# Table stores issued by ScalarE two behind its copies, head batches alone on SyncE, products announced by twos

## What was changed

ScalarE issues the table's stores itself: ahead of the copies of store n it waits for the copies of store n - 2 and issues that one; the last two follow its last copies. SyncE issues w_full, then the head's batches, each as soon as its gathers have landed. TensorE increments the semaphore s_pz only at every second product of the table; `told` holds the count at which each job is known to be done.

```diff
--- before.py
+++ after.py
@@ -23,6 +23,7 @@
 NRB = NZB + 3
 ZT = 2
 NZS = 8
+STORE_LATE = 2
 NY = 36
 NOH = 20
 NFP = 5
@@ -376,6 +377,9 @@
                         jobs += [("m", c - METAS_AT, part) for part in range(meta_parts(c - METAS_AT))]
         jobs += [("r", n) for n in range(NEPI)]
         at = {job: n for n, job in enumerate(jobs)}
+
+        announced = [job[0] != "z" or job[1] % 2 == 1 for job in jobs]
+        told = {job: sum(announced[:n]) + 1 for n, job in enumerate(jobs)}
         nth = {}
         def dve_takes(job):
             return job[0] == "z" and job[2] >= DVE_FROM and job[2] % (BANK // P) > 0 and job[1] % 2 == 1
@@ -429,9 +433,6 @@
         zview = table[:, :].rearrange("(n r) f -> n (r f)", r=R)
 
 
-        def head_due(n):
-            return max(0, min(NHB, int((62 + 3.05 * n / 2 - 34) / (1.28 * HB))))
-
         def store_filled(e, n):
 
             t, h = STORES[n]
@@ -520,19 +521,9 @@
                 e.dma_start(hd[b, :, :], ring[:, b % NRING, :, :].rearrange("p i f -> p (i f)")).then_inc(s_hst[b % NRING], 16)
 
 
-            stored = 0
-            for n, (t, h) in enumerate(STORES):
-                if n == 0:
-                    e.wait_ge(s_wcopy, 2 * F // CLS)
-                    e.dma_start(wd[:, :], wcopy.rearrange("p r f -> p (r f)")).then_inc(s_wd, 16)
-                while stored < head_due(n):
-                    store_head(stored)
-                    stored += 1
-                store_filled(e, n)
-                rows = LAST if t == NT - 1 else P
-                e.dma_start(zview[t * P:t * P + rows, h * ZT * BANK:(h + 1) * ZT * BANK],
-                            zst[0:rows, n % NZS, :, :].rearrange("p k n -> p (k n)")).then_inc(s_zst[n % NZS], 16)
-            for b in range(stored, NHB):
+            e.wait_ge(s_wcopy, 2 * F // CLS)
+            e.dma_start(wd[:, :], wcopy.rearrange("p r f -> p (r f)")).then_inc(s_wd, 16)
+            for b in range(NHB):
                 store_head(b)
             flag = fast_path_flag(e)
             with e.If(flag < 1):
@@ -675,7 +666,7 @@
                     e.dma_start(cols[h * F:(h + 1) * F, k:k + 1], v.rearrange("(f a) -> f a", a=1)).then_inc(s_cols, 16)
 
             def take(job, to, frm):
-                e.wait_ge(s_pz, at[job] + 1)
+                e.wait_ge(s_pz, told[job])
                 e.activation(to, frm, ACT.Copy).then_inc(s_ez, 1)
 
             def square(c):
@@ -692,7 +683,7 @@
 
                 kind, *c = splits[n]
                 b = bank_of(splits[n])
-                e.wait_ge(s_pz, at[splits[n]] + 1)
+                e.wait_ge(s_pz, told[splits[n]])
                 if kind == "resw":
                     to, frm = wp[:, 0, R, :], b[:, 0:F]
                 elif kind == "w":
@@ -714,11 +705,20 @@
                 e.wait_ge(s_rem, n + 1)
                 e.activation(xp[F:P, c, 0, 0:w], rem[F:P, n % 2, 0:w], ACT.Copy).then_inc(s_p2, 1)
 
+            def store(n):
+                t, h = STORES[n]
+                rows = LAST if t == NT - 1 else P
+                store_filled(e, n)
+                e.dma_start(zview[t * P:t * P + rows, h * ZT * BANK:(h + 1) * ZT * BANK],
+                            zst[0:rows, n % NZS, :, :].rearrange("p k n -> p (k n)")).then_inc(s_zst[n % NZS], 16)
+
             def products(tiles):
 
                 for n in range(tiles[0] * NST, (tiles[-1] + 1) * NST):
                     t, h = STORES[n]
                     rows = LAST if t == NT - 1 else P
+                    if n >= STORE_LATE:
+                        store(n - STORE_LATE)
                     if n == NZS - HALF * F // (ZT * BANK):
                         e.wait_ge(s_wd, 16)
                     if n >= NZS:
@@ -748,10 +748,12 @@
                         second_part(c)
                         products(tiles_of(c - 1)[2:])
             products(tiles_of(NCH - 1))
+            for n in range(len(STORES) - STORE_LATE, len(STORES)):
+                store(n)
             e.wait_ge(s_cols, 16 * 8)
             for n in range(NEPI):
                 w = epi_width[n]
-                e.wait_ge(s_pz, at["r", n] + 1)
+                e.wait_ge(s_pz, told["r", n])
                 e.activation(res[:, n, 0:w], bank_of(("r", n))[:, 0:w], ACT.Relu, bias=cols[:, 1:2]).then_inc(s_ez, 1)
 
             flag = fast_path_flag(e)
@@ -870,7 +872,7 @@
                 t0, t1 = c * BANK // P, min((c + 1) * BANK // P, NT)
                 e.wait_ge(s_ln, math.ceil(t1 / LNT))
                 if c >= 2:
-                    e.wait_ge(s_pz, at["x", c - 2] + 1)
+                    e.wait_ge(s_pz, told["x", c - 2])
                 e.tensor_tensor(xdup[:, c % 2, 0:t1 - t0, :, :],
                                 xr[:, t0:t1, :].unsqueeze(2).broadcast_to([P, t1 - t0, 2, F]),
                                 xfac[:, t0:t1].unsqueeze(2).unsqueeze(3).broadcast_to([P, t1 - t0, 2, F]),
@@ -989,7 +991,7 @@
                 what = METAS[n]
                 parts = [("m", n, k) for k in range(meta_parts(n))]
                 b = [bank_of(job) for job in parts]
-                e.wait_ge(s_pz, at[parts[-1]] + 1)
+                e.wait_ge(s_pz, told[parts[-1]])
                 if what == "hstats":
                     stats_of_head(b)
                 elif what == "zstats":
@@ -1290,8 +1292,10 @@
                 if c == 0 and n0 == 0:
                     e.wait_ge(s_xo, ch + 1)
                     e.wait_ge(s_p2, X0 + ch + 1)
-                three_parts(b, lambda px, pw: xp[:, ch, px, n0:n0 + P],
-                            lambda px, pw: wp[:, pw, c * CLS:(c + 1) * CLS, :].rearrange("p r f -> p (r f)")).then_inc(s_pz, 1)
+                last = three_parts(b, lambda px, pw: xp[:, ch, px, n0:n0 + P],
+                                   lambda px, pw: wp[:, pw, c * CLS:(c + 1) * CLS, :].rearrange("p r f -> p (r f)"))
+                if c % 2 == 1:
+                    last.then_inc(s_pz, 1)
 
             def residual(c):
                 b = bank(("r", c))
```

## What the kernel has to compute

```python
h = relu(layernorm(x))                     # x: 12500 x 64
W = einsum('rb,bio->rio', comp, basis)     # 64 relations, 64 x 64 each
msg = h[src] * norm                        # 200000 edges, dst sorted ascending
s = segment_sum(msg, etype * N + dst).reshape(R, N, -1)
y = relu(einsum('rni,rio->no', s, W) + bias) + relu(h @ res_w.T + res_b)
out = x + batchnorm(y) * gamma + beta      # over the nodes
```

## Baseline

| | before |
|---|---|
| median of three runs | 1972.31 us (1970.96 to 1972.58) |
| profiled execution, its own time | 1973.76 us |
| span of the profiled execution | 1971.8 us |
| busy: TensorE, VectorE, ScalarE, GpSimd | 81%, 53%, 51%, 75% |
| first table store issued / last one | 66.2 us / 660.0 us |
| chain that ended last | GpSimd 30% of the span (the table's gathers), issue 10% |
| GpSimd idle in the table's gathers | 312.3 us, of it 309.2 between one issue and the next |
| ScalarE idle for a landed store, in its copies | 118.6 us and 55.0 us (two groups of banks) |

### Profiler output for the unedited kernel

How to read it: one execution, slowest core, us unless ns; L and a number is a source line. 1 busy time by engine, 2 the same in 40 slices (tenths; PEclk the granted TensorE clock), 3 DMA queues, 4 the chain that set the end, 5 groups by cost and what they waited for, 6 DMA issues and landing times. The chain is left out here.

```text
span 1971.8 us, 29491 instructions
## 1 busy us (share of the span) xinstructions
PE 1600.7 (81%) x6571; PEld 815.3 (41%) x6571; DVE 1044.6 (53%) x3400; ACT 996.5 (51%) x2898; POOL 1477.9 (75%) x1567
## 2 busy tenths in 40 slices
PE   4799999999989847788788889988989999746445
PEld 4344344444334335555554554543434444222223
DVE  5532354544444147777766774764856747324332
ACT  3787555555545487776765763654735635000001
POOL 7777777777777777777777777777777777777774
PEclk9999999999999655555557557568576586856556
DMA  9799999999999722222221221211211211122112
GB/s 175 284 396 399 398 396 398 400 394 395 399 398 397 243 54 52 49 55 50 49 49 38 49 54 33 49 44 32 54 39 39 48 33 38 33 64 50 27 26 81
DMA packets 148577, 308.68 MB, mean 157 GB/s; under 512 B 52012, under 2 KB 52295, under 8 KB 148078
## 3 DMA queue, kind: packets, MB, share of 16 engines
q1 hardware_dynamic: 84242, 233.16, 30.8%
q0 software_dynamic: 49568, 50.86, 12.2%
q10 hardware_dynamic: 14588, 22.76, 4.2%
HBM read 80.28 MB, written 226.35 MB: 156 GB/s over the span
## 5 line engine op out<-in xcount | busy, mean ns | idle before, releaser
L642 POOL DMA_INDIRECT shared<-z_table,idx_all x1021 | 969.5, 950 | 312.3 <-issue 309.2
L614 POOL DMA_INDIRECT acc<-in_x,idx_all x520 | 495.5, 953 | 158.5 <-issue 158.5
L788 ACT ACTIVATE res<-res,hw 128x64 f32<-128x64 f32 x1056 | 357.0, 426 | 183.9 <-DVE hw L1191 183.9
L1144 DVE TENSOR_SCALAR shared<-iota,rel_all,wgt_all 128x36 f32<-128x36 f32 (+9 forms) x1035 | 309.5, 330 | 202.7 <-PE zps L1415 83.3
L1283 PE MATMUL zps<-wp,res 128*128 128x512 bf16 x1395 | 327.9, 381 | 16.3 <-DVE zst L1019 7.2
L679 ACT ACTIVATE zst<-zps 128x512 f32<-128x512 f32 (+1 forms) x332 | 190.4, 597 | 136.6 <-DMA z_table<-zst 118.6
L1415 PE MATMUL zps<-shared 128*64 128x52 f32 (+9 forms) x1026 | 190.9, 316 | 81.7 <-DMA shared<-z_table,idx_all 74.5
L1433 PE MATMUL mps<-wp,res 128*128 128x160 f32 (+4 forms) x432 | 211.2, 596 | 56.0 <-ACT res L788 56.0
L1415 PE MATMUL aps<-shared 128*64 128x36 f32 (+9 forms) x1016 | 188.5, 316 | 80.1 <-DMA shared<-z_table,idx_all 72.1
L1433 PE MATMUL zps<-wp,res 128*128 128x160 f32 (+4 forms) x414 | 207.7, 607 | 38.3 <-ACT res L788 36.3
L1415 PEld LDWEIGHTS zps<-shared 128*64 128x64 f32 x1026 | 121.6, 191 | 266.4 <-DMA shared<-z_table,idx_all 148.1
(11 more groups left out here) (225 smaller groups left out, 1502.0 us busy)
## 6 DMA issues: line engine op xcount, KB each, us to landing
z_table<-zst SPq DMA_DIRECT2D x388, 512.0 KB, 7.0
wp<-z_table SPq DMA_DIRECT2D x1536, 0.2 KB
head_rows<-acc SPq DMA_DIRECT2D x66, 256.0 KB, 6.6
res<-head_rows ACTq DMA_DIRECT2D x64, 256.0 KB
shared<-z_table,idx_all POOLq DMA_INDIRECT x1021, 2.4
acc<-in_x,idx_all POOLq DMA_INDIRECT x520, 5.6
wp<-z_table ACTq DMA_DIRECT2D x256, 0.2 KB
zst<-in_x ACTq DMA_DIRECT2D x12, 256.0 KB
```

What stands on the lines that cost most here:

```text
L614: e.indirect_dma_start(out=ring[:, b % NRING, i, :], out_offset=None, in_=x, in_offset=bass.IndirectOffsetOnAxis(ap=idx_first[:, t:t + 1] ...
L642: e.indirect_dma_start(out=ys[:, q % NY, :], out_offset=None, in_=table[:, :], in_offset=bass.IndirectOffsetOnAxis(ap=idx_all[:, col:col + ...
L788: last = e.activation(ab[:, t % NABS, a, :], hs[:, n % 2, i, :], ACT.Relu, scale=hw[:, n % 2, 0, i, a:a + 1], bias=hw[:, n % 2, 1, i, a:a ...
L1144: made = e.tensor_scalar(oh[:, t % NOH, 0:w], iota[:, 0:w], rel_all[:, col:col + 1], wgt_all[:, col:col + 1], ALU.is_equal, ALU.mult)
```

## On the chip

About level: a run takes 0.41% more time than it did.

| | before | after |
|---|---|---|
| median of eight runs each | 1972.61 us (1970.96 to 1973.95) | 1980.84 us (1979.53 to 1982.86) |
| ratio, 95% interval | | 1.0041 [1.003, 1.0052] |
| profiled execution, its time and span | 1973.76 us, 1971.8 us | 1982.21 us, 1980.2 us |
| first store of the table / first gather from it | 66.17 us / 669.99 us | 66.73 us / 675.77 us |

The account below looks back on a forecast made before the run. Transfers were taken to bound the table's landing, which GpSimd's table gathers await. Terms 2.5 + 1.3 + 2 = 5.8 us, less about 1.3, gave +4.5: 1976.8 us, range 1971.2 to 1984.

Parts of the forecast that it names:

- Direction and bottleneck: Table's landing before GpSimd's first table gather: transfers set it; earlier gains at most about 1.06 us, later costs fully; slower 52%.
- The start: Start of the table's stores: store 0 goes out about one pair of stores later, after two stores' copies, about +2.5 us.
- More head batches ahead of the table's end: Between first and last table store: two more head batches of 256 KB, 0.66 us each at 397 GB/s, +1.3 us.
- ScalarE short of time in the first 96 stores: While ScalarE copies alone: 0.37 us per issue against 0.31 idle per store, up to 6 us, partly overlapped, +2 us.
- nothing later: After the first 96 stores: ScalarE is half idle, so its issuing of stores costs 0.
- Announcing by twos: Table products: signalling every second one delays copies by one product in a ring of seven banks, costing 0.
- Less 1.3 us: End of the table's stores: gathers have ended while the late table drains alone, giving back about 1.3 us.
- The rival: Table stage: two queues feed transfers evenly, 1% more bandwidth (6 us) pays for all; 1971.5 us; within 0.2% given 45%.

## Review

### Why the prediction was right, and where its sum was not

**The main cause.** The change puts the table's stores into ScalarE's hardware queue and leaves the head's batches in SyncE's. With both queues feeding the saturated transfer engines, these moved 394 GB/s in place of 397 between 200 and 655 us, at the same busy share of 1.02. The table was complete 5.8 us later, and GpSimd, which cannot start its 1021 table gathers before, passed that on to the end: 1980.84 us against 1972.61 us, ratio 1.0041 [1.003, 1.0052]. What shows it is a kernel in which the queues were swapped: SyncE issued the table's stores the moment they were filled, and ScalarE issued the small head batches. There ScalarE issues no table store and waits for no copy before an issue, and still the engines moved 394 GB/s, and it took 1979.61 us (1.0031 [1.0019, 1.0043]). With ScalarE issuing only the first 96 stores, and SyncE everything after them from one queue, the time was 1973.41 us (1.0006 [0.9997, 1.0015]).

**Direction and bottleneck: right.** The prediction was 1976.8 us, 1971.2 to 1984, slower at 52%. Its frame held: GpSimd's last head gather and the table's landing lay about 1 us apart, so the change had nothing to win and every microsecond of a later table to lose; and the transfers, not an engine, set when the table lands. The first gather from the table moved from 669.99 to 675.77 us. That the stages behind only shift held as well: from that gather to the end ten of the eleven kernels take 1300.4 to 1302.9 us, the change 1304.4. The size is another matter. The sum came to +4.5 us, the kernel lost 8.2, and no term of the sum was found at its size, while the cause was not among them. That the time lies well inside the range is luck in part.

**The start, +2.5 us: too large, 0.6.** It was said that the first store would go out one pair later, since the row of two issues lasted 2.50 us. Most of that length was SyncE's waiting. ScalarE issued its first store at 66.73 us against 66.17, right after dispatching the copies before it.

**More head batches ahead of the table's end, +1.3 us: not found.** Two more batches were to go out between the first and the last table store. In the traces it is 59 for 58, since five instead of two go before the first store and two instead of six after the last. The bytes moved from 66 us to the table's landing, summed from the trace's packets, are 236.9 MB against 237.1. With SyncE made to keep the old schedule for the batches, the kernel took 1980.16 us (1.0041 [1.0028, 1.0055]), no better than the change; an effect of 1 us that run could not have shown.

**ScalarE short of time in the first 96 stores, +2 us, and nothing later: not shown.** An issue was priced at 0.37 us, from a stretch in which SyncE waited for copies between issues. In the change it took ScalarE a median of 0.65 us between 80 and 190 us and 1.07 us between 220 and 640. The kernel with ScalarE issuing just those 96 stores ended level all the same, and with stores three behind the copies an issue took 0.41 us in the later stretch and the loss stayed, so the length of the issues is not what cost the time. Later, where ScalarE is half idle, time was charged at zero; but a 256-byte transfer per slot issued by ScalarE from store 96 on cost 3.6 us (1.0018 [1.0009, 1.0027]). Whether that price is ScalarE's time or the small transfers' presence stays open; if it is ScalarE's time, a busy share of half does not mean that an issue is free.

**Announcing by twos, 0: right.** Alone it took 1972.95 us, 1.0001 [0.9992, 1.001].

**Less 1.3 us, for gathers that have ended while the late table drains alone: not seen.** The drain was not faster. From 655 us to the table's landing the transfers moved 285 GB/s before and 272 after.

**The rival: right object, wrong sign.** The strongest way to the other side was said to be that two queues feed the transfers more evenly and bring 1% more bandwidth. They brought 0.8% less (394 for 397 GB/s). This is the step that failed: the two queues were given no cost in the sum, only a possible gain. The Trainium skill, page "DMA: Bandwidth & Descriptors", section "Issuing engines are not separate DMA queues", says that transfers issued by several engines run on the same 16 DMA engines and interleave, and that issuing from several saves only issue time. The traces agree that nothing is gained, and add a loss that the page does not state.

**How the loss adds up.** Up to 200 us nothing is lost: 47.95 MB moved between 80 and 200 us against 47.91 before, and 86.2 stores of the table had landed against 85.8. Between 200 and 655 us it is 1.55 MB less, 3.9 us at 397 GB/s. Those bytes are moved later, while the last stores drain at 272 to 285 GB/s: from 655 us to the table's landing 5.4 MB in 19.8 us against 4.0 MB in 14.0. That is the whole of the 5.8 us. It is arithmetic from one trace of each kernel, not a separate measurement.

**What was ruled out.** Slower stores: from its issue a store of the table took a median of 10.3 us to land in place of 7.0, which looks like the cause and is not. Before, SyncE issued almost without a pause (1.23 us an issue) and a filled slot waited 3.9 us for it, in the change 0.8; from filled to landed it was 10.9 us in both. Issuing late: by the same figures the change issues sooner after the filling. SyncE holding each store back by one slot took 1973.71 us (1.0003 [0.9994, 1.0012]). The number of stores under way: with stores three behind the copies a store landed 8.8 us after its issue and the rate was 395 GB/s, with one queue and the extra small transfers it was 8.7 us and 397 GB/s. ScalarE waiting for VectorE's copies before an issue: with its stores three behind the copies instead of two, these waits fall from 27.8 to 4.2 us and the time stays at 1980.4 us. They count when the stores are only one behind: 86.4 us of them and 37.7 us of waits for its own copies, 385 GB/s, 1996.88 us.

**What stays open.** Why two queues make the same busy engines move less was not shown. The Trainium skill, page "DMA: Bandwidth & Descriptors", section "Queues, rings and completion order", says that each DMA engine takes turns between the queues that it has work for, a packet at a time. No run here shows the order of packets, and the section says nothing of a lower rate. In every run the two queues were SyncE's and ScalarE's; no other pair was tried. Swapping the queues accounts for 6.3 of the 8.2 us by the medians; the rest may be ScalarE's time, and the intervals overlap. The two profiled executions differ by 8.4 us, of which 5.8 lie ahead of the first table gather. The other 2.6 lie behind it, with gathers of 952 ns in place of 950; kernels with the same loss do not show this part, and its cause is open.

### What to carry to other kernels

Where the transfers of a stage are saturated, moving one stream to another engine's queue is a change to the transfers and not only to who spends the issue time: compare the bytes moved before and after, at equal busy share. Do not compare times to landing between two issuing engines as the profile gives them, from the issue on. An engine that issues without a pause lets filled buffers wait ahead of the issue, so count from the filled buffer: here 10.9 us in both kernels, where the profile says 7.0 and 10.3. And price an issue in the stretch where it will stand: SyncE's took 0.37 us by one reading and 1.23 us in the long stretch.

### What the runs showed of the hardware that was not expected

- Table stores and head batches from two hardware queues, at saturation: 394 to 395 GB/s (five kernels); from one queue: 396 to 398 (five kernels, among them the one with the extra transfers of 256 bytes in ScalarE's queue). All are for 200 to 655 us, one profiled execution each; the kernel one behind is left out. The second queue carried only 11.9 of 178.8 MB. In the early stretch (80 to 200 us) there was no such difference (399 GB/s before, 400 after, 399 with the queues swapped).
- While the transfers were saturated, SyncE's issue of a 512 KB store lasted a median of 1.23 us (276 issues between 220 and 640 us, kernel before). ScalarE's lasted 1.07 us two behind the copies, 0.41 three behind and 0.34 one behind, where the engines were not always full (share 1.00).
- GpSimd's gathers of the head landed in 5.5 to 5.7 us with one queue for the stores and 6.1 to 6.2 with two (medians, 220 to 640 us; 5.6 in the kernel one behind).
- Two behind is enough to hide ScalarE's wait for its own copies (0.5 us in 455 us); one behind is not (37.7 us).
